# Where two strips' normalisation stands inside a step: ScalarE behind v_hi 1, GpSimd behind the seven v_lo

## The chip, the cores and the metric

The kernel runs on all 8 cores of one Trainium2 chip. The batch of 32 images is cut into 8 shares of 4 images; the cores do the same work on different images and exchange nothing. The metric is the device time in microseconds of the slowest core. All times in this document are microseconds unless marked ns; times in the trace count from the start of the span of the profiled core.

## The reference, cut to what matters

The input x is (32, 64, 112, 112) in float32. Two layers with a residual follow each other:

```
x = x + conv3x3(groupnorm(x), sign(w) * alpha)            # layer 0
h = w_in @ groupnorm(x)                                   # 64 -> 256 channels, per pixel
h = irfft2(rfft2(h in 8x8 patches) * fft_filt)            # a filter in each patch
h = depthwise_conv3x3(h, w_dw)                            # 256 channels
x = x + w_out @ (gelu(h[:128]) * h[128:])                 # layer 1, back to 64 channels
```

The first convolution's weights are +1 or -1 times a factor per channel. Group normalisation takes 32 groups of two channels over the whole image, so layer 1 of an image can start only when layer 0 of that image is complete.

## The kernel before, in words

**Tiling.** A core takes its 4 images as two pairs. The two images of a pair lie one above the other on the 128 partitions (2 x 64 channels). An image is cut into 14 strips of 8 rows. X holds the strips in SBUF; the sums of layer 0 and then of layer 1 are written back over them.

**Layer 0 for a strip.** ScalarE normalises the strip twice: `strip32` (L546) writes a float32 copy n32, `strip16` (L552) a float16 copy, the high half. GpSimd (POOL in the profile) subtracts the two in `low_strip` (L494): what float16 lost, the low half. SyncE then moves both halves into the ring S by four DMAs (`fold`, L403): two for the high half behind `act_shi`, two for the low half behind POOL's `pool_slo`, in this order. TensorE convolves S with the signs in `convolution` (L976), 36 matmuls or a few more per strip; since the taps reach one row further, the convolution of strip j waits until strip j + 1 lies in S (`folded(n, j + 1)`). VectorE adds the result to X (`convolved`, L757) and takes its statistics (`stats_1`, L765). n32 and the halves have two buffers each, so `strip32(j)` waits for the low half of strip j - 2 and `strip16(j)` until that strip was folded.

**Layer 1 for a strip.** It is a pipeline over steps, one strip per step. In step t of a pair: TensorE transposes strip t, transforms it (L987, L997), and widens the strip of the step before to 256 channels (`widened`, L1008); VectorE multiplies by the filter (`filtered`, L782); TensorE evaluates it at the nodes of a fast convolution (`evaluated`, L1022) in seven parts, numbered 0 to 6; VectorE weights each part into v32 (`weighted`, L792), which has three buffers; ScalarE rounds it to float16 (`high_nodes`, L587: **v_hi** 0 to 6); POOL makes the rest (`low_nodes`, L500: **v_lo** 0 to 6). `weighted` waits for the v_lo three parts before it. In the following step TensorE interpolates from v_hi and v_lo (`interpolated(third, half)`, L1039: three thirds of the columns, two halves of the channels); VectorE adds the rows carried from the strip above (`carried0`, L802, `carried1`, L810), ScalarE does `gelu` (L600) and keeps the edge rows (`keep0`, L605, `keep1`, L611), VectorE gates (`gated`, L824), TensorE projects (`projected`, L1052), VectorE adds to X (`residual`, L775), and SyncE stores the strip (L419).

**Order.** Every engine runs its instructions in the order in which they are written; semaphores tie the engines together. `image` is written once for each engine and lists, step by step, what that engine does. The first pair has 13 steps there, the second 14, and one more ends it: 28 steps in all.

**Two layers beside each other.** The strips of the second pair that layer 0 has not done when layer 1 of the first pair begins are done inside the first pair's steps (`more` is true only then). `NORM_STEPS` says which strips are normalised in which step: strips 9 and 10 in step 9, 11 and 12 in step 10, 13 in step 11. `conv_strips` says which are convolved: 8 and 9 in step 10, 10 and 11 in step 11, 12 and 13 in step 12. TensorE does these two convolutions in a row, behind `interpolated(0, 1)` and ahead of `interpolated(1, 0)`:

```
convolution(n + 1, first, SLOT[3])
pe.wait_ge(*gate_kept(*up, 0))
convolution(n + 1, second, SLOT[0])
```

Strip 8 (`EARLY`) is normalised in step 1 at a place of its own.

**Where the strips stand in a step before the change.** On ScalarE the first strip stands ahead of `gelu` 1 and v_hi 1, the second between v_hi 1 and v_hi 2. On POOL the first stands between v_lo 3 and v_lo 4, the second between v_lo 5 and v_lo 6. SyncE's order in a step is: the store of a finished strip, then the folds of that step's strips.

Of the kernel before, what the change touches and what calls it, by code (L numbers as in the profile page):

```python
# [99 lines left out]
def build(nc, x, conv_w, alpha, w_in, w_dw, filt, w_out, forward, pick, pair, apart, identity, nodes, taps, ext, out):  # L100
# [47 lines left out]
    NV = len(V_GROUPS)  # L148
# [23 lines left out]
    with ctx:  # L172
# [132 lines left out]
        def low_half(n, j):  # L305

            at = n * STRIPS + j
            return (dve_slo, at + 1) if at < FIRST else (pool_slo, at + 1 - FIRST)

        def folded(n, j):  # L310

            at = n * STRIPS + j
            if at < FIRST:
                return dma_fold[0], FOLD
            return dma_fold[at % 2], FOLD * (at // 2 + 1 - at % 2)

        def item(b, t, lag, prev, front):

            if t >= lag:
                return (b, t - lag) if front else None  # L320
            return (b - 1, t - lag + STRIPS) if prev else None
# [5 lines left out]
        def strip(n, s):  # L327
            return X[:, slot(n, s) * ROWS:(slot(n, s) + 1) * ROWS, :]
# [35 lines left out]
        def v_of(v, at):  # L364

            grp, side = V_GROUPS[at]
            k0, k1 = GROUPS[grp]
            return v[:, side, :, k0:k1, :] if side is not None else v[:, :, :, k0, :]

        def v32_of(b, s, at):  # L370

            whole = v32[:, v_buf(b, s, at)]
            return whole if V_GROUPS[at][1] is not None else whole.rearrange("q p s c -> q s p c")
# [100 lines left out]
        @block.gpsimd  # L474
        def _(pool):
            nc.gpsimd.memset(m_half[:], -0.5).then_inc(pool_zero, 1)
            for edge in (0, PITCH - 1):
                nc.gpsimd.memset(halves[:, :, :, :, edge:edge + 1], 0.0).then_inc(pool_zero, 1)
            pool.wait_ge(pool_zero, N_ZERO)

            def rstd_x(n):

                pool.wait_ge(dve_grpx, n * 4 + 3)
                nc.gpsimd.tensor_tensor(rstdx[n][:], vex[n][:], m_half[:], ALU.pow).then_inc(pool_rstdx, 1)

            def rstd_1(n):

                pool.wait_ge(dve_grp1, n * 4 + 3)
                nc.gpsimd.tensor_tensor(rstd1[:], ve1[:], m_half[:], ALU.pow).then_inc(pool_rstd1, 1)

            def low_strip(n, j):

                pool.wait_ge(act_shi, n * STRIPS + j + 1)
                nc.gpsimd.tensor_tensor(halves[:, j % 2, 1, :, 1:1 + W], n32[:, j % 2],  # L494
                                        halves[:, j % 2, 0, :, 1:1 + W], ALU.subtract).then_inc(pool_slo, 1)

            def low_nodes(b, s, at):

                pool.wait_ge(act_vhi, NV * (b * STRIPS + s) + at + 1)
                nc.gpsimd.tensor_tensor(v_of(v_lo, at), v32_of(b, s, at), v_of(v_hi, at), ALU.subtract).then_inc(pool_vlo, 1)  # L500

            def image(n, prev, front, more):

                for t in range(0 if n else 1, STRIPS if front else MID):
                    b, s = item(n, t, MID, prev, front)
                    strips = NORM_STEPS.get(t, ()) if more else ()
                    if more and t == GROUP1_STEP:
                        rstd_1(n + 1)
                    low_nodes(b, s, 0)
                    if more and t == FILL_STEP:  # L510
                        low_strip(n + 1, EARLY)
                    for at in range(1, 4):
                        low_nodes(b, s, at)
                    if strips:
                        low_strip(n + 1, strips[0])
                    low_nodes(b, s, 4)
                    low_nodes(b, s, 5)
                    if len(strips) > 1:
                        low_strip(n + 1, strips[1])
                    low_nodes(b, s, 6)  # L520

            rstd_x(0)
            for j in range(FIRST, STRIPS):
                low_strip(0, j)
            rstd_x(1)
            for j in range(len(EARLY_BANKS) - 1):
                low_strip(1, j)
            rstd_1(0)
            for j in range(len(EARLY_BANKS) - 1, FILL[0] + 1):
                low_strip(1, j)  # L530
            for j in range(FILL[0] + 1, EARLY):
                low_strip(1, j)
            for n in range(PAIRS + 1):
                image(n, n > 0, n < PAIRS, n + 1 < PAIRS)

        @block.scalar
        def _(act):
            def strip32(n, j):

                if n and j == 0:  # L540
                    act.wait_ge(dve_grpx, n * 4 + 4)
                if n and j == LATE_FROM:
                    act.wait_ge(dma_late, 16 * len(LATE_CHUNKS))
                if n or j >= 2:
                    act.wait_ge(*low_half(n, j - 2))
                nc.scalar.activation(n32[:, j % 2], strip(n, j), ACT.Identity, bias=nbx[n][:], scale=rstdx[n][:])  # L546

            def strip16(n, j):

                if n or j >= 2:  # L550
                    act.wait_ge(*folded(n, j - 2))
                nc.scalar.activation(halves[:, j % 2, 0, :, 1:1 + W], strip(n, j), ACT.Identity, bias=nbx[n][:],  # L552
                                     scale=rstdx[n][:]).then_inc(act_shi, 1)
# [35 lines left out]
            def gelu(b, s, third):  # L589

                i = b * STRIPS + s
                unit = YB * i + third
                r0, r1 = win_rows(s)
                if s:
                    act.wait_ge(dve_c0, c_count(b, s, third))
                else:
                    act.wait_ge(pe_y, UNITS * i + 2 * third + 1)
                if unit >= 2:
                    act.wait_ge(dve_y1, unit - 1)
                nc.scalar.activation(gel[:, unit % 2, :, r0:r1, :], y_of(b, s, third, 0)[:, :, r0:r1, :], ACT.Gelu).then_inc(act_y0, 1)  # L600

            def keep0(b, s, third):

                if s < STRIPS - 1:
                    nc.scalar.activation(carry[:, 0, third], y_of(b, s, third, 0)[:, :, P:EXT, :], ACT.Copy).then_inc(act_y0, 1)  # L605
# [7 lines left out]
            def image(n, prev, front, more):  # L613

                for t in range(0 if n else 1, STRIPS if front else MID):
                    b, s = item(n, t, MID, prev, front)
                    up = item(n, t, UP, prev, front)
                    strips = NORM_STEPS.get(t, ()) if more else ()
                    if up:
                        gelu(*up, 0)  # L620
                        keep0(*up, 0)
                    if front:
                        pixels(n, t, SLOT[3])
                    high_nodes(b, s, 0)
                    if up:
                        keep1(*up, 0)
                    if more and t == FILL_STEP:
                        strip32(n + 1, EARLY)
                        strip16(n + 1, EARLY)
                    if strips:  # L630
                        strip32(n + 1, strips[0])
                        strip16(n + 1, strips[0])
                    if up:
                        gelu(*up, 1)
                        keep0(*up, 1)
                    high_nodes(b, s, 1)
                    if len(strips) > 1:
                        strip32(n + 1, strips[1])
                        strip16(n + 1, strips[1])
                    high_nodes(b, s, 2)  # L640
                    if up:
                        gelu(*up, 2)
                        keep0(*up, 2)
                    high_nodes(b, s, 3)
                    if up:
                        keep1(*up, 1)
                    if front:
                        spectrum(n, t, SLOT[0])
                    if up:
                        keep1(*up, 2)  # L650
                    high_nodes(b, s, 4)
                    if front:
                        if t < STRIPS - 1:
                            normalise_patches(n, t + 1, True)
                        elif more:
                            normalise_patches(n + 1, 0, True)
                    high_nodes(b, s, 5)
                    high_nodes(b, s, 6)
# [24 lines left out]
            for n in range(PAIRS + 1):  # L683
                image(n, n > 0, n < PAIRS, n + 1 < PAIRS)
# [545 lines left out]
```

## Time and profile before

| what | value |
|---|---|
| median of 3 runs | 670.24 (669.81 to 672.68) |
| the profiled execution | 669.77 |
| its span on the slowest core, first to last instruction | 667.7 |
| spans of the eight cores | 659.8 to 667.7 |
| mean granted TensorE clock of the cores | 0.991 to 0.997 of full speed |
| v_lo (L500) | 196 of them, 415.1 busy, mean 2141 ns |
| low halves of strips on POOL (L494) | 26, 47.6 busy, mean 1832 ns |
| v_hi on ScalarE (L587) | 196, 204.0 busy, mean 1054 ns |
| convolution matmuls (L976) | 1068, 104.0 busy, 13.6 of idle ahead of them, 12.9 of it for the DMAs into S |
| DMAs into S | 104 of 114 KB and 4 of 228 KB, median 2.3 and 4.1 from issue to landing |

How to read it: the span is what one core's instructions cover, the time of the execution lies around it. An engine's busy time counts its instructions, not its waits. "Idle ahead" of a group is the time in which the engine had nothing to do just before an instruction of it, with the work that ended the wait. A plain step of layer 1 is 17.7 long (v_lo 0 of one step to v_lo 0 of the next, 258.32 to 276.03). The starts of v_lo 0 put step 9 at 276.03, step 10 at 298.1, step 11 at 324.2 and step 12 at 348.25.

### The profile page before, as it was taken

The page shows a single profiled execution, that of the slowest core. Times are in us where ns is not written, and L with a number is a line of the kernel's source. Part 1 is how long each engine was busy: PE and PEld are TensorE (multiplying, and loading weights), DVE is VectorE, ACT ScalarE, POOL GpSimd, SP SyncE. Part 2 cuts the span into 40 slices and gives each one's busy share as a digit, 9 for nine tenths or more (in the row PEclk, how much of TensorE's full clock was granted, in tenths as well). Part 3 has the DMA queues.
Part 4 walks back from the last instruction along what each step waited for, and adds up shares of the span by engine and source line. Part 5 has one row for each costly group of instructions (what it writes and reads, how often), then busy time and mean ns, then how long its engine had stood idle before and what let it go on. Part 6 is the DMA issues. An engine that isn't in the chain of part 4 may idle for free.

```text
span 667.7 us, 26419 instructions; the slowest of 8 cores (659.8 to 667.7 us)
## 1 busy us (share of the span) xinstructions
PE 599.0 (90%) x11784; PEld 369.5 (55%) x11784; DVE 576.1 (86%) x747; ACT 414.9 (62%) x576; POOL 465.1 (70%) x233
## 2 busy tenths in 40 slices
PE   0239999999999999899999899999999999999984
PEld 0125766556666555556566465556666666665642
DVE  4776876788999999878788999999999999999994
ACT  0125655447777777876465576677777777767752
POOL 0024543378888888695684688888888888788884
PEclk9998999999999999989999999999999999999999
DMA  8896754210000030120310000000000000000001
GB/s 265 283 240 182 197 122 100 57 30 4 26 30 30 31 140 30 44 72 16 86 44 3 29 30 30 34 27 30 30 31 30 29 6 29 30 30 31 30 29 60
DMA packets 17543, 43.17 MB, mean 65 GB/s; under 512 B 3254, under 2 KB 11288, under 8 KB 17432
## 3 DMA queue, kind: packets, MB, share of 16 engines
q1 hardware_dynamic: 17432, 41.50, 20.9%
q8 instruction: 93, 1.52, 0.9%
q14 instruction: 18, 0.15, 0.1%
HBM read 15.57 MB, written 12.85 MB: 43 GB/s over the span
## 4 chain that ended last, share of the span: by engine, by line
PE 40%; DVE 22%; POOL 15%; issue 8%; DMA 7%; ACT 5%; SPq 1%; DVEq 0%; ACTq 0%; POOLq 0%
POOL v_lo L500 14%; PE PS L1022 13%; PE PS L976 11%; DVE v L792 9%; PE PS L1039 7%; DVE hf L782 6%; PE PS L1008 6%; DMA S<-halves 4%; ACT v_hi L587 3%; DMA X<-in_x 3%; DVE X L775 2%; PE PS L1052 1%; POOL halves L494 1%; PE PS L997 1%; DVE PS L802 1%
## 5 line engine op out<-in xcount | busy, mean ns | idle before, releaser
L500 POOL TENSOR_TENSOR v_lo<-v,v_hi 128x1024 f16<-128x1024 f32 x196 | 415.1, 2141 | 111.5 <-ACT v_hi L587 111.4
L792 DVE TENSOR_TENSOR v<-PS,smul 128x1024 f32<-128x1024 f32 x196 | 233.3, 1216 | 13.3 <-POOL v_lo L500 10.5
L587 ACT ACTIVATE v_hi<-v 128x1024 f16<-128x1024 f32 x196 | 204.0, 1054 | 52.5 <-PE PS L1039 47.4
L1022 PE MATMUL PS<-hf,c_nodes 64*64 64x512 f32 (+1 forms) x1792 | 189.4, 548 | 1.1 <-DVE hf L782 1.1
L1039 PEld LDWEIGHTS PS<-c_ext,v_hi 64*128 64x128 f16 x3360 | 99.5, 93 | 47.9 <-DVE v L792 37.1
L1039 PE MATMUL PS<-c_ext,v_hi 64*128 64x60 f16 (+2 forms) x3360 | 111.1, 186 | 15.7 <-DVE v L792 8.4
L782 DVE TENSOR_TENSOR hf<-PS,mult 128x1024 f32<-128x1024 f32 (+1 forms) x112 | 120.8, 1081 | 1.2 <-PE PS L1008 1.2
L976 PE MATMUL PS<-S,csign 128*64 128x448 f16 (+2 forms) x1068 | 104.0, 355 | 13.6 <-DMA S<-halves 12.9
L1022 PEld LDWEIGHTS PS<-hf,c_nodes 64*64 64x64 f32 x1792 | 60.6, 132 | 97.4 <-issue 42.2
L1039 PE MATMUL PS<-c_ext,v_lo 64*128 64x60 f16 (+2 forms) x3360 | 110.4, 185 | 1.7 <-issue 1.7
L1008 PE MATMUL PS<-win_sb,xf 64*128 64x256 f32 x784 | 107.0, 396 | 1.3 <-DVE v L792 1.3
L1039 PEld LDWEIGHTS PS<-c_ext,v_lo 64*128 64x128 f16 x3360 | 98.4, 93 | 6.2 <-issue 1.9
L976 PEld LDWEIGHTS PS<-S,csign 128*64 128x64 f16 x1068 | 64.6, 114 | 51.7 <-issue 15.5
L494 POOL TENSOR_TENSOR halves<-n,halves 128x896 f16<-128x896 f32 x26 | 47.6, 1832 | 47.1 <-ACT halves L552 47.1
L1008 PEld LDWEIGHTS PS<-win_sb,xf 64*128 64x128 f32 x784 | 68.3, 187 | 19.8 <-issue 6.1
L824 DVE TENSOR_TENSOR g<-PS,gel 128x608 f32<-128x608 f32 (+2 forms) x84 | 66.2, 788 | 9.3 <-PE PS L1039 1.1
L600 ACT ACTIVATE gel<-PS 128x608 f32<-128x608 f32 (+2 forms) x84 | 56.4, 671 | 21.9 <-DVE PS L802 21.9
L567 ACT ACTIVATE xT<-PS 128x896 f32<-128x896 f32 x28 | 25.7, 917 | 67.3 <-PE PS L987 67.3
L552 ACT ACTIVATE halves<-X,norm 128x896 f16<-128x896 f32 x28 | 31.5, 1129 | 55.9 <-DVE norm L717 28.2
L757 DVE SCALAR_TENSOR_TENSOR X<-PS,alpha_sb,X 128x896 f32<-128x896 f32 x28 | 32.2, 1149 | 30.5 <-PE PS L976 30.2
L1052 PE MATMUL PS<-g,wout_sb 128*64 128x448 f32 (+2 forms) x224 | 49.5, 559 | 0.9 <-DVE v L792 0.5
L997 PE MATMUL PS<-c_fwd,xT 64*128 64x64 f32 x784 | 49.3, 274 | 0.0
(50 smaller groups left out, 395.2 us busy)
## 6 DMA issues: line engine op xcount, KB each, us to landing
S<-halves SPq DMA_DIRECT2D x104, 114.0 KB, 2.3
X<-in_x SPq DMA_DIRECT2D x12, 896.0 KB, 9.9
out_x<-X SPq DMA_DIRECT2D x23, 448.0 KB, 2.6
X<-in_x SPq DMA_DIRECT2D x4, 448.0 KB, 13.5
out_x<-X SPq DMA_DIRECT2D x3, 392.0 KB, 3.0
out_x<-X SPq DMA_DIRECT2D x2, 504.0 KB, 3.1
S<-halves SPq DMA_DIRECT2D x4, 228.0 KB, 4.1
hf<-in_x SPq DMA_DIRECT2D x1, 896.0 KB, 6.9
```

What stands on the lines that cost most here:

```text
L500: nc.gpsimd.tensor_tensor(v_of(v_lo, at), v32_of(b, s, at), v_of(v_hi, at), ALU.subtract).then_inc(pool_vlo, 1)
L587: nc.scalar.activation(v_of(v_hi, at), v32_of(b, s, at), ACT.Copy).then_inc(act_vhi, 1)
L600: nc.scalar.activation(gel[:, unit % 2, :, r0:r1, :], y_of(b, s, third, 0)[:, :, r0:r1, :], ACT.Gelu).then_inc(act_y0, 1)
L782: nc.vector.tensor_tensor(hf[:, :, k0:k1, :], PS[:, bank:bank + 2, 0:(k1 - k0) * C2].rearrange("p i (k c) -> p i k c", c=C2), mult[:].unsq ...
L792: nc.vector.tensor_tensor(v32[:, v_buf(b, s, at)], PS[:, bank:bank + 2, :].rearrange("p i (k c) -> p i k c", c=C2), smul[:].unsqueeze(1).u ...
L824: nc.vector.tensor_tensor(g[:, :, r0:r1, third * YC:(third + 1) * YC], y_of(b, s, third, 1)[:, :, r0:r1, :], gel[:, unit % 2, :, r0:r1, :] ...
L976: last = nc.tensor.matmul(PS[r * C:(r + 1) * C, bank + h, i0 * W:(i0 + m) * W], csign[:, tap, :], S[:, r, row:row + m, 1 + dx:1 + dx + W], ...
L997: last = nc.tensor.matmul(PS[:, bank + patch, k * P * P:(k + 1) * P * P], xT[own, k, :], c_fwd[own, own], start=True, stop=True)
L1008: last = nc.tensor.matmul(PS[:, bank + r, (k - k0) * C2:(k - k0 + 1) * C2], xf[half, k, :], win_sb[half, :], start=True, stop=True)
L1022: last = nc.tensor.matmul(PS[img * 64:(img + 1) * 64, bank + patch, col:col + (k1 - k0) * C2], c_nodes[own, which * 64:(which + 1) * 64], ...
L1039: last = nc.tensor.matmul(y_of(b, s, third, half)[:, img, :, col - third * YC:end - third * YC], v[rows, j % 2, j // 2 % 2, j // 4, half * ...
L1052: last = nc.tensor.matmul(PS[img * C:(img + 1) * C, bank + q, 0:(r1 - r0) * HALF_W], wout_sb[:], g[:, img, r0:r1, 1 + q * HALF_W:1 + (q + ...
```

## The change

In the three steps that normalise strips, ScalarE does both strips in a row behind v_hi 1, and POOL makes both low halves behind v_lo 6. In all other steps the order is the same as before: the lists of strips are empty there, and the seven v_lo come in the same order. The number of instructions, their sizes, the semaphores and the waits are unchanged. SyncE's code is unchanged too; its low-half DMAs wait for POOL's low halves wherever these stand.

```
 POOL, image():
                     low_nodes(b, s, 0)
                     if more and t == FILL_STEP:
                         low_strip(n + 1, EARLY)
-                    for at in range(1, 4):
+                    for at in range(1, NV):
                         low_nodes(b, s, at)
-                    if strips:
-                        low_strip(n + 1, strips[0])
-                    low_nodes(b, s, 4)
-                    low_nodes(b, s, 5)
-                    if len(strips) > 1:
-                        low_strip(n + 1, strips[1])
-                    low_nodes(b, s, 6)
+                    for j in strips:
+                        low_strip(n + 1, j)
 ScalarE, image():
-                    if strips:
-                        strip32(n + 1, strips[0])
-                        strip16(n + 1, strips[0])
                     if up:
                         gelu(*up, 1)
                         keep0(*up, 1)
                     high_nodes(b, s, 1)
-                    if len(strips) > 1:
-                        strip32(n + 1, strips[1])
-                        strip16(n + 1, strips[1])
+                    for j in strips:
+                        strip32(n + 1, j)
+                        strip16(n + 1, j)
                     high_nodes(b, s, 2)
```

## Rows read from the trace of the kernel before

**Rows 1.** The page: engines' busy time, share, instructions; granted clock in 40 slices, in tenths.
```profile
PE 599.0 (90%) x11784; PEld 369.5 (55%) x11784; DVE 576.1 (86%) x747; ACT 414.9 (62%) x576; POOL 465.1 (70%) x233
...
PEclk9998999999999999989999999999999999999999
```
**Rows 2.** Timeline of POOL, step 9: start, duration, engine, line, operation, count, [idle before].
```profile
284.03 4.22 POOL L500 TENSOR_TENSOR v_lo<-v,v_hi 128x1024 f16<-128x1024 f32 x2 [0.86 <-ACT v_hi L587]
288.22 1.83 POOL L494 TENSOR_TENSOR halves<-n,halves 128x896 f16<-128x896 f32 x1
...
294.20 1.83 POOL L494 TENSOR_TENSOR halves<-n,halves 128x896 f16<-128x896 f32 x1
```
**Rows 3.** The chain of waits, steps 9 to 12: start, duration, what.
```profile
296.56 3.52 DMA S<-halves
300.08 0.14 issue
300.21 3.63 PE PS L976 x36
...
321.90 7.06 PE PS L976 x84
...
347.01 6.91 PE PS L976 x72
```
**Rows 4.** Timeline of PE, steps 8 to 10.
```profile
264.57 0.18 PE L1039 MATMUL PS<-c_ext,v_hi 64*128 64x20 f16 x2
...
284.76 0.20 PE L1039 MATMUL PS<-c_ext,v_hi 64*128 64x20 f16 x2 [2.31 <-ACT carry L605]
...
296.34 3.62 PE L976 MATMUL PS<-S,csign 128*64 128x448 f16 x36
...
310.96 0.18 PE L1039 MATMUL PS<-c_ext,v_hi 64*128 64x20 f16 x2
...
315.06 1.13 PE L1008 MATMUL PS<-win_sb,xf 64*128 64x256 f32 x8 [0.44 <-DVE v L792]
```
**Rows 5.** Timeline of ScalarE, steps 9 to 11.
```profile
282.90 1.05 ACT L587 ACTIVATE v_hi<-v 128x1024 f16<-128x1024 f32 x1
...
287.77 1.05 ACT L587 ACTIVATE v_hi<-v 128x1024 f16<-128x1024 f32 x1
...
304.88 0.68 ACT L600 ACTIVATE gel<-PS 128x608 f32<-128x608 f32 x1 [4.45 <-DVE PS L802]
...
307.61 1.13 ACT L552 ACTIVATE halves<-X,norm 128x896 f16<-128x896 f32 x1
309.03 1.06 ACT L587 ACTIVATE v_hi<-v 128x1024 f16<-128x1024 f32 x1 [0.29 <-PE PS L1039]
...
334.14 1.06 ACT L587 ACTIVATE v_hi<-v 128x1024 f16<-128x1024 f32 x1 [2.33 <-PE PS L1039]
...
339.22 1.05 ACT L587 ACTIVATE v_hi<-v 128x1024 f16<-128x1024 f32 x1
```
**Rows 6.** Line 403, four DMAs from 290 to 293: issue in ns, time to landing.
```profile
L403 SPq DMA_DIRECT2D S<-halves x4: 461/568/928, 290.1 to 292.2; - x4
...
DMA to landing us min/median/max: 2.2/2.3/2.6
```
**Rows 7.** Timeline of DVE, steps 8 and 9.
```profile
266.58 1.22 DVE L792 TENSOR_TENSOR v<-PS,smul 128x1024 f32<-128x1024 f32 x1
...
283.27 1.22 DVE L792 TENSOR_TENSOR v<-PS,smul 128x1024 f32<-128x1024 f32 x1 [2.05 <-POOL v_lo L500]
```
**Rows 8.** Stretches: length, busy (count) of each engine, granted clock, DMA share, GB/s.
```profile
49.90:56.90 7.00, 6.96 (x44) 3.53 (x46) 0.51 (x1) 4.21 (x4) 3.66 (x2) 0.59 0.56 165
284.70:288.70 4.00, 3.94 (x66) 2.12 (x66) 2.43 (x4) 3.07 (x6) 4.00 (x3) 0.62 0.01 2
```
**Rows 9.** Timeline of PE, the first pair's convolutions early in the span.
```profile
49.94 16.71 PE L976 MATMUL PS<-S,csign 128*64 128x448 f16 x150 [3.87 <-DMA S<-halves]
68.01 4.21 PE L976 MATMUL PS<-S,csign 128*64 128x448 f16 x48 [1.36 <-DMA S<-halves]
```

## The prediction of the changed kernel's time

> **What bounds the kernel now.** I read the page's busy times first, then POOL's timeline around the three steps that the diff touches, then the chain of waits through them, and at last PE, ScalarE and VectorE at each place the chain names.
>
> PE is busy 90% of the span, DVE 86%, POOL 70%, ACT 62% [rows 1]: no engine has a whole step to spare, and only PE and DVE are near their end. `NORM_STEPS` gives strips to steps 9, 10 and 11 of the first pair alone (9 and 10; 11 and 12; 13), so three steps of 28 change. In POOL's timeline of step 9 v_lo 2 and 3 take 4.22 (2.11 each), a strip of 1.83 stands behind them (288.22), and another behind v_lo 5 (294.20) [rows 2]. The chain shows who needs these strips: behind the second one, which ends at 296.03, its transfer lands 3.52 after its issue, at 300.08, and at 300.21 PE starts 36 matmuls of 3.63 [rows 3]. These are the convolution of strip 9 in step 10, which needs strip 10 in S. PE's own rows say the same: the convolution of strip 8 starts at 296.34, right behind other work, and only strip 9's had to wait (0.25, from 299.96 to 300.21) [rows 3, 4]. So the low halves arrive now just as PE asks. Strips of step t are consumed by the convolutions of step t+1, which come behind some 11 us of PE work after `interpolated(2, 1)` (284.76 to 296.34 in step 9) [rows 4].
>
> **The change part by part.** No instruction is added or removed; five strip pairs on ScalarE and five on POOL move, and with POOL's the DMAs of S. SP issues each strip's low part behind `pool_slo`, so two of its four transfers move with it.
>
> *POOL in step 9, then the first wait.* On ScalarE v_hi 1 now precedes both strips, but v_hi 2 comes behind the same work as before, at 282.90 [rows 5], and so does everything up to v_hi 4 (287.77, ends 288.82). v_lo 2 and 3 therefore end at 288.25 as before [rows 2]. v_lo 4 then starts at 288.9 (v_hi 4), and three v_lo of 2.11 end at 295.2. Strip 9 follows, to 297.0 (1.8 from start to start of the next), strip 10 to 298.8. From the end of a strip on POOL to PE's start I count one issue of SP (0.57), a landing of 2.3 behind the second issue, and 0.14 of issue on PE [rows 3, 6]: 3.0. PE gets strip 9 at 300.05 and, by its order, needs it for the convolution of strip 8 at 296.34 [rows 4]: it stops 3.7. The second convolution finds its strip there: 298.8 and two further issues of strip 10's high part give a landing near 303, against 303.7 when the first convolution is done. The 0.25 of the old wait goes: **+3.45**. The price of the landing has two sides: 2.2 at best [rows 6], 3.52 as in the chain when a store stands behind [rows 3], so 3.3 to 4.7.
>
> *ScalarE in step 10.* Here the order costs. Strip 11 filled an idle stretch: the next row, gelu 1 at 304.88, shows 4.45 idle behind it, waiting for a VectorE add that waits for the convolutions [rows 5]. Now strip 11 stands behind v_hi 1, with strip 12. A strip takes two activations of 1.13 (307.61), of which 0.1 each overlaps with the next, so 2.06, and v_hi 2 had waited only 0.29 (309.03) [rows 5]: v_hi 2, gelu 2 and the carry behind it come 2.06 - 0.29 - 0.1 = 1.65 later. `interpolated(2, 1)` needs that carry; it started at 310.96 without idling [rows 4]. VectorE hides a part. In step 8 weighted 5 ended 3.23 after that start (264.57 to 267.80), in step 10 `widened` 1, which waits for it, came 4.10 after (315.06) [rows 4, 7]: 0.85 of other work lay between. So **+0.8**, with nothing and 1.65 as ends. In step 11, one strip of 2.06 fits into the 2.33 that v_hi 2 idles at 334.14 [rows 5]: nothing.
>
> *The second and third wait.* Step 10 has the same shape as step 9. From the start of `interpolated(2, 1)`: v_lo 3 ends 3.5 later (288.25 less 284.76 in step 9), three v_lo take 6.33, the first strip 1.8, the way to PE 3.0: 14.6. PE reaches the convolutions of step 11 10.94 after it (310.96 to 321.90 [rows 3, 4]), less the 0.85 hidden above: 10.1. PE stops **4.5** for strip 11. (What ScalarE's delay costs more, this wait costs less: together 14.6 + 1.65 - 10.94 = 5.3, however it is split.) In step 11 v_hi 4 is at 339.22, ends at 340.27 [rows 5]; v_lo 4 to 6 end at 346.67, strip 13 at 348.47, PE has it at 351.5, and the convolution of strip 12 stood at 347.01 [rows 3]: **+4.5**. Step 12's second convolution needs no new strip.
>
> *The clock.* A stop of PE is not paid by its length alone. After 2.31 of idling at 284.76 [rows 4] the granted clock has a mean of 0.62 over the 4.00 from 284.7: 1.5 of PE's time lost, some 3.0 of it being at the lower level (1.2 GHz for 2.4). After 3.87 of idling (49.94) it is 0.59 over 7.00: 2.85 lost, 5.7 at the lower level [rows 8, 9]. After 1.36 (68.01) 48 matmuls took 4.21, no slower each than 36 in 3.62 [rows 4, 9]. The three new stops, of 3.7 to 4.5, are longer than 2.31 and about as long as 3.87, so each costs 1.5 to 2.85 more; nearest in place is the lower row, nearest in length the higher, and I take 2.0: **+6.0**. ScalarE's 1.65 is nearer to 1.36: nothing.
>
> The Trainium skill, TensorE: Matmul & The Clock Gate, section HAM oscillation — how this bites in real kernels, tells of a kernel whose waits for DMA of 3 to 5 us were each followed by some 1.67 us at half rate. By that figure a stop here would cost an estimated 0.8 instead of 2.0, and the sum would be 3.6 lower; this case's trace shows longer stretches (3.0 and 5.7), and the trace decides.
>
> *What is gained.* v_hi 1 and v_lo 1 come 2.0 earlier in step 9, and the wait of 2.05 that weighted 4 has for v_lo 1 (283.27) goes [rows 7]. It is worth nothing: PE's next work, `interpolated(2, 1)`, waits for ScalarE's carry until 284.76 [rows 4], and that one doesn't move. The next late thing is this carry. Between the rows at 300.21 and 347.01 the chain has no piece of POOL [rows 3], so its freed time buys nothing in steps 10 and 11.
>
> *Sum.* 3.45 + 0.8 + 4.5 + 4.5 + 6.0 = 19.25 us on the profiled execution of 669.77 (span 667.7 and 2.07 around it): 689.0. The median of the runs is 0.47 above the profiled one: **689.5**. SP's stores wait behind the later folds, but no load and no convolution waits for those stores; only the end would, and the last store is far off.
>
> **The rivals.**
>
> *The waits come, the clock stays.* 13.25 alone: 683.5. For it: the clock of the 40 slices is under 9 tenths only in two of them [rows 1]. Against it: each stop is longer than 2.31.
>
> *Slack takes part of the waits back.* PE's wait for VectorE at `widened` 1 (0.44 at 315.06 [rows 4]) could vanish once VectorE has caught up during a stop, and POOL, drained by the stop, could bring the next strips as much sooner: 0.9 for each of three stops and no loss by the clock, 13.25 - 2.7: about 680.8. Against it: from each convolution on, the chain runs through PE itself [rows 3].
>
> *Faster.* POOL's seven v_lo without a gap would be worth something if the next step's start hung on v_lo 4 to 6. The price is the 2.05 of weighted 4 and the 0.25 before strip 9's convolution: 667.9. It decides from the point where both low halves of step 9 would be on POOL's output by 293.3, that is 3.0 ahead of 296.34: then no convolution waits. The rows put the first at 297.0, 3.7 too late [rows 2, 5], so v_lo 4 to 6 would have to be nearly free.
>
> *It doesn't matter.* If another transfer held the convolutions and the strips were early anyway, all would stay at 670. The wait at 300.21 names the strips' DMA, so hardly.
>
> **How the numbers follow.** Forecast 0.74 (its own range 684 to 695), clock stays 0.11, slack 0.08, faster 0.04, no change 0.03. Ends of the unknowns: waits from 12.95 (landing 2.2 three times) to 15.7 (3.52 behind the store in two of them), the clock from 0 to 8.55; that is 683.2 to 694.5 on the median; with a little of slack's case, 681.5 to 695. It leaves out faster, no change, most of slack and the tails. A measurement here can't tell a change under 0.5% from none (666.9 to 673.6): faster 0.04, same 0.03, slower 0.93.
>
> **What would show it.** In the profile after: POOL's strips of step 9 behind v_lo 6, the first ending 0.7 behind the old start of strip 8's convolution; PE idling 3.5 to 4.5 ahead of the first convolution of steps 10, 11 and 12, each time released by the DMA into S; the granted clock at 0.50 behind these; v_hi 2 of step 10 straight behind four strip activations, with PE idling some 1.6 at `interpolated(2, 1)`; weighted 4 of step 9 without its wait. The total of PE's waits for the DMA into S rises by 12. I am wrong if the first convolution of step 10 starts without idling, or if a step's later waits shrink by what its stop adds.

## The result: 2.4% slower, with three stops of TensorE ahead of the convolutions

The changed kernel takes 687.71 (median of four executions), the kernel before 670.16 beside it: a ratio of 1.0243, 95% interval 1.0219 to 1.0267, or 16.3. One of the four (754.82) had one die at a granted clock of 0.82; without it the median is 687.54, and the ratio leaves it out. The profiled execution took 685.47, its span 683.5 on core 3. The spans of the eight cores went from 659.8 to 667.7 before to 677.9 to 683.5, their median by 16.8; core 3 alone went from 665.8 to 683.5. The mean granted clock of the cores fell from 0.991 to 0.997 before to 0.978 to 0.987.

The rows below are of core 3 of the changed kernel; those of before are of core 0, the slowest in each. The page of the changed kernel, its busy times (share of the span, instructions) and the group of the convolution's matmuls (busy, mean ns | idle ahead, releaser):

```profile
PE 604.4 (88%) x11784; PEld 372.4 (54%) x11784; DVE 576.6 (84%) x747; ACT 415.5 (61%) x576; POOL 465.0 (68%) x233
...
L968 PE MATMUL PS<-S,csign 128*64 128x448 f16 (+2 forms) x1068 | 108.1, 365 | 22.7 <-DMA S<-halves 22.0
```

Against [rows 1] no engine is busier by more than 0.6 except TensorE (PE by 5.4, its weight loads, PEld, by 2.9), with the same 11784 matmuls: it ran part of them at a lower clock, as the stretches below show. The convolution group waits 22.0 for the DMAs into S instead of 12.9.

POOL's timeline of the changed kernel in step 9 (start, duration, engine, line, operation, count, [idle before]); it answers to [rows 2]:

```profile
283.05 4.22 POOL L500 TENSOR_TENSOR v_lo<-v,v_hi 128x1024 f16<-128x1024 f32 x2 [2.90 <-ACT v_hi L582]
287.92 6.34 POOL L500 TENSOR_TENSOR v_lo<-v,v_hi 128x1024 f16<-128x1024 f32 x3 [0.65 <-ACT v_hi L582]
294.22 3.61 POOL L494 TENSOR_TENSOR halves<-n,halves 128x896 f16<-128x896 f32 x2
```

Both low halves now stand behind v_lo 6, the first from 294.22, and 0.65 is all that POOL idles ahead of v_lo 4. The chain of waits follows the first strip of each step to its transfer (start, duration, what):

```profile
287.92 6.34 POOL v_lo L500 x3
294.26 1.80 POOL halves L494
...
296.59 2.30 DMA S<-halves
...
316.45 10.55 POOL v_lo L500 x5
327.00 1.81 POOL halves L494
...
329.33 2.26 DMA S<-halves
...
351.62 6.34 POOL v_lo L500 x3
357.96 1.80 POOL halves L494
...
360.28 2.31 DMA S<-halves
```

In [rows 3] the chain ran through PE from 300.21 to 347.01 without a piece of POOL. Now it leaves PE in each of the three steps, goes to POOL's v_lo 4 to 6 (in step 10, where v_hi 2 comes late, v_lo 2 to 6) and the strip behind them, and comes back to PE by a DMA of 2.3. The second strip of a step (10, 12) costs nothing more: the rows of both convolutions run on without a stop between them.

PE's rows with the stops that this makes, against [rows 4]:

```profile
283.77 0.20 PE L1031 MATMUL PS<-c_ext,v_hi 64*128 64x20 f16 x2 [2.38 <-ACT carry L600]
...
299.02 9.45 PE L968 MATMUL PS<-S,csign 128*64 128x448 f16 x72 [3.60 <-DMA S<-halves]
...
317.17 0.18 PE L1031 MATMUL PS<-c_ext,v_hi 64*128 64x20 f16 x2 [1.42 <-ACT carry L600]
...
331.73 8.50 PE L968 MATMUL PS<-S,csign 128*64 128x448 f16 x84 [2.70 <-DMA S<-halves]
...
362.72 8.21 PE L968 MATMUL PS<-S,csign 128*64 128x448 f16 x72 [4.43 <-DMA S<-halves]
```

Four stops are new: 3.60, 1.42, 2.70 and 4.43. The stop of 2.38 stood there before (2.31). The 72 matmuls of step 12 took 6.91 before and take 8.21 now. The stretches behind the four stops (length, busy (count) of each engine, granted clock, DMA share, GB/s), which answer to [rows 8]:

```profile
299.00:308.50 9.50, 9.48 (x80) 5.65 (x81) 2.30 (x3) 0.00 (x0) 0.91 (x1) 0.74 0.29 87
317.00:322.00 5.00, 4.83 (x70) 2.61 (x72) 3.22 (x5) 4.72 (x8) 5.00 (x3) 0.66 0.01 3
331.70:340.30 8.60, 8.57 (x94) 5.59 (x96) 2.31 (x3) 0.00 (x0) 0.96 (x1) 0.83 0.32 98
362.70:371.00 8.30, 8.28 (x82) 5.30 (x84) 2.31 (x3) 0.00 (x0) 0.00 (x0) 0.84 0.06 23
```

Length times what is missing to 1.00: 2.5, 1.7, 1.5 and 1.3 of PE's time lost. The second stretch is the surprise: it follows a stop of only 1.42.

ScalarE in step 10, against [rows 5]:

```profile
309.51 0.68 ACT L595 ACTIVATE gel<-PS 128x608 f32<-128x608 f32 x1 [12.05 <-DVE PS L794]
...
311.21 1.14 ACT L541 ACTIVATE n<-X,norm 128x896 f32<-128x896 f32 x1
...
314.30 1.13 ACT L547 ACTIVATE halves<-X,norm 128x896 f16<-128x896 f32 x1
315.32 1.05 ACT L582 ACTIVATE v_hi<-v 128x1024 f16<-128x1024 f32 x1
```

It idles 12.05 ahead of gelu 1, all through PE's stop and the two convolutions, and only then does the two strips in four activations from 311.21 to 315.43, with v_hi 2 right behind them, whose followers PE waits for.

From point to point on PE, before and after (starts of `interpolated(2, 1)`, and of the convolutions):

| stretch | before | after | more |
|---|---|---|---|
| `interpolated(2, 1)` of step 9 to the convolutions of step 10 | 11.58 | 15.25 | 3.67 |
| these two convolutions | 7.50 | 9.45 | 1.95 |
| from there to `interpolated(2, 1)` of step 10 | 7.12 | 8.70 | 1.58 |
| to the convolutions of step 11 | 10.94 | 14.56 | 3.62 |
| these two | 7.06 | 8.50 | 1.44 |
| to the convolutions of step 12 | 18.05 | 22.49 | 4.44 |
| these two | 6.91 | 8.21 | 1.30 |
| sum | 69.16 | 87.16 | 18.00 |

So the whole loss lies in these three steps. The table sets core 3 after against core 0 before. With each core set against itself, the same way, from `interpolated(2, 1)` of step 9 to the end of the last convolution, is 17.0 to 18.9 longer, 17.9 in the mean, and the whole span 17.3 in the mean. What differs from core to core is the split. The first wait is 2.27 to 3.60 long, the second 2.62 to 4.35 and the third 4.43 to 4.47. Behind the stop at `interpolated(2, 1)` of step 10 (1.40 to 1.42) the clock fell on six cores; on cores 6 and 7 it stayed at 1.00, and there the second wait is 4.35 and 4.31.

### The profile page after: what moved, and what is told of

Its sections match the earlier page's. It is cut to its first block, busy times and chain, and to the rows that moved or that the text cites. A ratio compares the mean times of both kernels' runs of the same rounds, so it can differ in the third digit from the quotient of the medians.

```text
span 683.5 us, 26419 instructions; the slowest of 8 cores (677.9 to 683.5 us)
## 1 busy us (share of the span) xinstructions
PE 604.4 (88%) x11784; PEld 372.4 (54%) x11784; DVE 576.6 (84%) x747; ACT 415.5 (61%) x576; POOL 465.0 (68%) x233
## 4 chain that ended last, share of the span: by engine, by line
PE 37%; DVE 21%; POOL 18%; issue 8%; ACT 7%; DMA 7%; SPq 1%; DVEq 0%; ACTq 0%; POOLq 0%
POOL v_lo L500 16%; PE PS L968 12%; PE PS L1014 12%; DVE v L784 9%; DVE hf L774 7%; PE PS L1031 6%; PE PS L1000 5%; ACT v_hi L582 4%; DMA S<-halves 4%; DMA X<-in_x 3%; DVE X L767 2%; POOL halves L494 2%; ACT halves L547 1%; DVE PS L794 1%; DVE g L816 1%
## 5 line engine op out<-in xcount | busy, mean ns | idle before, releaser
L968 PE MATMUL PS<-S,csign 128*64 128x448 f16 (+2 forms) x1068 | 108.1, 365 | 22.7 <-DMA S<-halves 22.0
L968 PEld LDWEIGHTS PS<-S,csign 128*64 128x64 f16 x1068 | 67.6, 117 | 62.0 <-issue 29.5
```

Source lines behind the costliest of these rows:

```text
L968: last = nc.tensor.matmul(PS[r * C:(r + 1) * C, bank + h, i0 * W:(i0 + m) * W], csign[:, tap, :], S[:, r, row:row + m, 1 + dx:1 + dx + W], ...
```

## The experiments

Times stand beside the kernel before, run on the same chip (668.97 for the first four, 669.47 and 668.88 for the next two pairs).

**POOL's half of the change alone.** ScalarE stands as before:

```
 ScalarE, image(), against the changed kernel:
+                    if strips:
+                        strip32(n + 1, strips[0])
+                        strip16(n + 1, strips[0])
                     if up:
                         gelu(*up, 1)
                         keep0(*up, 1)
                     high_nodes(b, s, 1)
-                    for j in strips:
-                        strip32(n + 1, j)
-                        strip16(n + 1, j)
+                    if len(strips) > 1:
+                        strip32(n + 1, strips[1])
+                        strip16(n + 1, strips[1])
```

> The POOL half of the change alone: both low halves behind v_lo 6, ScalarE's strips where they were before. Theory (PE waits for strips whose low halves now come last on POOL): the three waits ahead of the first convolution of steps 10, 11 and 12 stay, about 3.6, 4.4 and 4.4 us, each with a clock fall worth 1.3 to 2.2; PE's stop of 1.4 at interpolated(2, 1) in step 10 and the clock fall behind it go. Sum about +17, 687 us, as slow as the whole change. Rival (a good part of the loss is ScalarE's new order): without it the loss shrinks by at least the 1.4 of the stop and the 1.6 of its clock fall, 684.5 us or less.

Measured: 686.09, ratio 1.0246 (1.0215 to 1.0276). By the times, POOL's half costs all that the whole change costs. PE's rows of this kernel (core 3; line 971 is the convolution):

```profile
296.85 8.55 PE L971 MATMUL PS<-S,csign 128*64 128x448 f16 x72 [2.92 <-DMA S<-halves]
...
327.84 8.43 PE L971 MATMUL PS<-S,csign 128*64 128x448 f16 x84 [4.39 <-DMA S<-halves]
...
358.79 9.84 PE L971 MATMUL PS<-S,csign 128*64 128x448 f16 x72 [4.47 <-DMA S<-halves]
```

There is no stop at `interpolated(2, 1)` of step 10, and the second wait is 4.39 instead of 2.70. So most of what ScalarE's order costs in step 10 comes off the wait that follows: that one ends when POOL's strip lands, whenever PE arrives. What is left is that ScalarE's order puts this landing off. From the end of the first pair of convolutions to the start of the second it is 18.06 before, 22.44 here and 23.26 in the changed kernel: 0.8 for ScalarE's half, which is less than the two times can tell apart.

**ScalarE's half alone.** POOL stands as before:

```
 POOL, image(), against the changed kernel:
-                    for at in range(1, NV):
+                    for at in range(1, 4):
                         low_nodes(b, s, at)
-                    for j in strips:
-                        low_strip(n + 1, j)
+                    if strips:
+                        low_strip(n + 1, strips[0])
+                    low_nodes(b, s, 4)
+                    low_nodes(b, s, 5)
+                    if len(strips) > 1:
+                        low_strip(n + 1, strips[1])
+                    low_nodes(b, s, 6)
```

> The ScalarE half alone: both strips in a row behind v_hi 1, POOL's low halves in mid-step as before. Theory: no wait at all ahead of the first convolutions; what is left is PE's stop of 1.4 at interpolated(2, 1) in step 10 and the clock fall behind it (1.6), which no later wait hides now: +2 to +3, about 672.8 us. Rival (ScalarE's order is a good part of the loss): +5 or more, 675 us. Second rival (the stop is lost in VectorE's slack and the clock fall counts for nothing): within 1 us of the kernel before.

Measured: 671.64, ratio 1.0025 (1.0002 to 1.0047), so +1.7, just under what was expected; the interval, 0.1 to 3.1, doesn't rule out the second rival's "within 1". PE's row in step 10 (core 0):

```profile
314.82 0.20 PE L1036 MATMUL PS<-c_ext,v_hi 64*128 64x20 f16 x2 [1.41 <-ACT carry L605]
```

The stop is there, 1.41 long, with no long wait behind it to hide in. Ahead of the convolutions of this core PE waits no more than before. The clock fell behind the stop on two of the eight cores, this one and core 6, against six of eight in the changed kernel. On the other six PE comes sooner, and a wait of 0.38 to 0.48 for the DMA stands ahead of the second convolution of step 11.

**The first low half back.** The changed kernel, with POOL's first strip behind v_lo 3 again and the second left behind v_lo 6:

```
-                    for at in range(1, NV):
+                    for at in range(1, 4):
+                        low_nodes(b, s, at)
+                    for j in strips[:1]:
+                        low_strip(n + 1, j)
+                    for at in range(4, NV):
                         low_nodes(b, s, at)
-                    for j in strips:
+                    for j in strips[1:]:
                         low_strip(n + 1, j)
```

> The changed kernel, but a step's first low half goes back behind v_lo 3; only the second stays behind v_lo 6. Theory (what counts is that the first convolution's strip lands before PE arrives): steps 10 and 12 lose their first waits; the second convolutions of steps 10 and 11 wait about 1 us each; with ScalarE's stop and its clock fall about +5, 675 us. Rival (any low half behind v_lo 6 costs the same, since PE needs both strips in one row of convolutions): steps 10 and 11 keep 3.5 to 4.5 each with their clock falls, +11, 681 us.

Measured: 673.98, ratio 1.0071 (1.0042 to 1.0100), +4.75 where +5 was expected; the rival's +11 falls. PE's rows (core 7):

```profile
298.13 3.63 PE L972 MATMUL PS<-S,csign 128*64 128x448 f16 x36 [1.02 <-DMA S<-halves]
...
326.88 5.04 PE L972 MATMUL PS<-S,csign 128*64 128x448 f16 x42 [2.58 <-DMA S<-halves]
```

Both rows are second convolutions of their step: the first strip is in time, the second 1.02 and 2.58 late (about 1 was expected of each). Most of the loss is the place of the **first** low half: back ahead of three v_lo, 6.3 of POOL's time, it makes 11.5 of the 16.3 good.

**Keeping PE busy in the waits.** To weigh the clock by itself: the changed kernel, with matmuls thrown in ahead of the first convolution of each step, 34, 26 and 42 of them, whose sums are overwritten. They read rows of S that are already there:

```
+            def keep_warm(n, j, bank, count):
+                row = (n * H + j * ROWS) % RING
+                for k in range(count):
+                    r, h = k % 2, k // 2 % 2
+                    nc.tensor.matmul(PS[r * C:(r + 1) * C, bank + h, 0:TILE], csign[:, 4, :],
+                                     S[:, r, row:row + HALF_ROWS, 1:1 + W], ...)
...
                         pe.wait_ge(act_xT, n * STRIPS + t + 1)
+                        keep_warm(n + 1, first, SLOT[3], {8: 34, 10: 26, 12: 42}[first])
                         convolution(n + 1, first, SLOT[3])
```

> The changed kernel, with matmuls on old data put into the three waits (34, 26 and 42 of 448 columns, into the bank that the convolution behind them overwrites), so that PE has work while it waits. Theory (a stop costs its length and then the lower clock): the waits end when they ended, the granted clock stays at 1.00 through the three pairs of convolutions, which take 7.3 instead of 9.45, 8.5 and 8.2: about 4.7 us faster than the changed kernel, 683 us. Rival (the convolutions are slow behind a wait for another reason, as memory traffic of the folds, or the clock falls all the same): 687.5 us or more, up to 1 us above the changed kernel where the added matmuls overrun a wait.

Measured: 682.37, ratio 1.0201 (1.0163 to 1.0239): 2.8 less than the changed kernel where 4.7 was expected, and the intervals overlap, so the trace has to carry the reading. The convolutions of step 10, in PE's timeline (core 7):

```profile
303.80 7.05 PE L968 MATMUL PS<-S,csign 128*64 128x448 f16 x72
```

and the three stretches behind the waits (the granted clock is the last column but two):

```profile
303.80:311.30 7.50, 7.50 (x112) 4.46 (x112) 2.30 (x3) 0.00 (x0) 0.00 (x0) 1.00 0.32 100
334.00:341.80 7.80, 7.64 (x122) 5.22 (x122) 2.31 (x3) 0.00 (x0) 1.00 (x1) 1.00 0.36 108
365.10:372.60 7.50, 7.45 (x114) 4.60 (x114) 2.30 (x3) 0.00 (x0) 0.00 (x0) 1.00 0.00 2
```

The clock stays at 1.00, and 72 matmuls take 7.05 instead of 9.45. So the slow convolutions of the changed kernel come from PE's having stood still, not from the DMAs beside them, of which there are as many here (100 and 108 GB/s against 87 and 98). On cores 4 and 6 the thrown-in matmuls ran out 2.38 and 2.08 before the second wait ended, and there the clock is at 0.80 in the second pair; all other pairs of the eight cores ran at 1.00. In the mean of the cores the three pairs take 4.6 less than in the changed kernel. A part is given back, since two waits end later: the first by 0.9 (from `interpolated(2, 1)` of step 9) and the third by 1.2 (from the end of the second pair). The chain of waits in the third:

```profile
361.44 3.67 DMA S<-halves
```

The DMA into S that took 2.31 in the changed kernel takes 3.67 here. On all eight cores the low half's transfers in this wait land after 2.2 to 2.5 at best and 3.3 to 3.8 at worst, against 2.1 to 2.3 in the changed kernel.

**The same, away from S.** Do the thrown-in matmuls hold up the transfer because they read the tile that it writes?

```
-                                     S[:, r, row:row + HALF_ROWS, 1:1 + W], ...)
+                                     csign[:, 0:7, :].rearrange("p t o -> p (t o)"), ...)
```

> As the kernel with matmuls put into the three waits, but they read the signs csign on both sides and not the ring S. There the two DMAs that end the third wait took 2.2 to 3.8 to land instead of 2.2 or 2.3, and the wait ended 1.2 later. Theory (matmuls that read S hold up the DMAs that write S): landings back at 2.3, the third wait ends 1.2 sooner, 1 to 3 us faster than with the matmuls on S, ratio 1.016. Rival (PE's running as such, with the code that it fetches, holds them up): landings of 2.2 to 3.8 as before, ratio 1.020.

Measured: ratio 1.0206 (1.0174 to 1.0238). The two low-half DMAs of the third wait on core 0, first in the changed kernel:

```profile
DMA to landing us min/median/max: 2.2/2.2/2.3
```

then with thrown-in matmuls that read S (core 0):

```profile
DMA to landing us min/median/max: 2.5/3.2/3.8
```

and with thrown-in matmuls that read elsewhere (core 0):

```profile
DMA to landing us min/median/max: 2.5/3.1/3.7
```

That theory falls: off S the landing is as late. Nor is it PE's running as such. In the second wait PE ran through the whole of both low-half transfers on cores 2 and 7 of the run on S, and on core 4 of the run off S, and the last of them landed after 2.29, 2.27 and 2.31. The rival had also named the code that PE fetches, and there the trace shows something. The DMA queues in the third wait (packets, MB, share of 16 engines), core 7 with matmuls on S, 361 to 365.2:

```profile
q1 hardware_dynamic: 300, 0.68, 51.2%
q8 instruction: 1, 0.02, 1.8%
```

and core 3 of the changed kernel, 359.7 to 362.7, where this is the only queue:

```profile
q1 hardware_dynamic: 234, 0.50, 55.2%
```

One load of instructions, a packet of 16 KB that takes 1.24 from 362.58 on, runs beside the transfer that took 3.67. By the packets in the traces such a load, 0.90 to 1.76 long, runs beside the last transfer of the third wait on all eight cores of both runs with thrown-in matmuls, and on none of the changed kernel. So the late landing goes with a load of instructions that falls into the wait. That the thrown-in matmuls bring it there, since PE then goes on in its code, isn't shown.

**One strip a step.** If the lead of the strip over its convolution is what counts, spread the five strips over five steps, one each, well ahead of use. Steps 7 to 11 do strips 9 to 13; ScalarE does its strip ahead of `pixels` (behind gelu 0), POOL its low half ahead of v_lo 0, that is right behind the seven v_lo of the step before:

```
-    NORM_STEPS = {t: tuple(j for j in (EARLY + 2 * (t - CONV_FROM) + 3, EARLY + 2 * (t - CONV_FROM) + 4) if j < STRIPS)
-                  for t in range(CONV_FROM - 1, CONV_TO)}
+    NORM_STEPS = {t: (t + 2,) for t in range(CONV_FROM - 3, CONV_TO)}
 POOL, image(), against the changed kernel:
+                    for j in strips:
+                        low_strip(n + 1, j)
                     low_nodes(b, s, 0)
...
                         low_nodes(b, s, at)
-                    for j in strips:
-                        low_strip(n + 1, j)
 ScalarE, image():
                         keep0(*up, 0)
+                    for j in strips:
+                        strip32(n + 1, j)
+                        strip16(n + 1, j)
                     if front:
                         pixels(n, t, SLOT[3])
...
                     high_nodes(b, s, 1)
-                    for j in strips:
-                        strip32(n + 1, j)
-                        strip16(n + 1, j)
```

> One strip a step instead of two (strips 9 to 13 in steps 7 to 11), each at least a step ahead of its convolution; ScalarE does it ahead of pixels, where a plain step idles 2.16, POOL makes the low half ahead of v_lo 0, that is behind the seven v_lo of the step before, the same place in POOL's order as in the changed kernel. Theory (what the changed kernel pays for is the lead of the strip over its convolution, not POOL's place as such): no wait ahead of any convolution of steps 10 to 12, and step 9's stop of 2.3 at interpolated(2, 1) with its clock fall (1.5) goes as well: 3 to 4 us faster than the kernel before, ratio 0.995. Rival (a low half behind v_lo 6 delays v_lo 0 and with it weighted 3 of every such step): slower than the kernel before, +1 for each of five steps, ratio 1.007.

Measured: 664.71, ratio **0.9926 (0.9903 to 0.9948)**, 4.9 less than the kernel before: faster than both kernels. POOL's rows around step 9 of this kernel (core 7):

```profile
275.24 2.17 POOL L499 TENSOR_TENSOR v_lo<-v,v_hi 128x1024 f16<-128x1024 f32 x1
...
291.51 1.87 POOL L493 TENSOR_TENSOR halves<-n,halves 128x896 f16<-128x896 f32 x1
293.29 2.18 POOL L499 TENSOR_TENSOR v_lo<-v,v_hi 128x1024 f16<-128x1024 f32 x1
```

and all its engines from 276 to 292 (columns as above):

```profile
276.00:292.00 16.00, 16.00 (x338) 9.51 (x338) 15.26 (x20) 13.79 (x21) 14.57 (x8) 1.00 0.14 46
```

The same stretch of the kernel before:

```profile
276.00:292.00 16.00, 13.69 (x266) 8.64 (x266) 12.12 (x16) 14.14 (x20) 12.24 (x6) 0.89 0.11 25
```

Step 9, from v_lo 0 to v_lo 0, is 18.05 long (275.24 to 293.29) instead of 22.07 (276.03 to 298.1); PE is busy throughout, at a granted clock of 1.00, and does 338 matmuls where it did 266. By the trace, the gain (4.0 of the 4.9 in this step) is what two strips in step 9 had cost the kernel before: the 2.31 for which PE waited for ScalarE's carry [rows 4], and the clock behind that [rows 8]. From 276 to 360, which takes in all six convolutions, PE's longest stop is 0.44.

**Is the spreading enough?** The kernel before, with only the new `NORM_STEPS` line, each strip at the old first place:

> One strip a step as well, but at the first strip's places of the kernel before: ScalarE ahead of gelu 1, POOL between v_lo 3 and v_lo 4. Theory: the strip's 2.06 on ScalarE against the 1.44 that v_hi 2 idles in a plain step costs 0.6 in steps 7 to 9 at most; step 9's stop of 2.3 and its clock fall go: 2 to 4 us faster than the kernel before, ratio 0.9955, within 1.5 us of the other. Rival (POOL, 70% busy, can't take a strip in the middle of a plain step without delaying v_lo 4 to 6 and the next step): no faster than the kernel before.

Measured: 678.75, ratio 1.0132 (1.0108 to 1.0156). A clear miss, on the other side of no change; the rival, no faster than before, has the number. The trace names a cause that neither had. ScalarE's and PE's rows of step 8 (core 2; the stop is 1.44 to 5.49 over the eight cores):

```profile
267.99 1.13 ACT L545 ACTIVATE n<-X,norm 128x896 f32<-128x896 f32 x1 [5.61 <-DMA X<-in_x]
...
270.94 0.20 PE L1038 MATMUL PS<-c_ext,v_hi 64*128 64x20 f16 x2 [5.49 <-ACT carry L604]
```

and the chain ahead of them:

```profile
252.98 1.81 POOL halves L493
...
254.80 0.46 SPq L402
...
256.13 0.58 SPq L390
...
257.24 10.72 DMA X<-in_x
```

Strip 10 comes with the late load of the input (line 390, 10.72 long), and SyncE, which runs in order, issues it behind step 7's fold (line 402), which now waits for a low half in the middle of POOL's step. The expectation went by three engines and left out SyncE's queue. In the kernel above the low half stands ahead of v_lo 0, so the fold is through early: there SyncE issues the load at 240.80 (core 7), here at 256.13.

**The late load ahead of the fold.** The same kernel, SyncE's order changed in one step:

```
                         for chunk in LATE_CHUNKS:
                             load_x(n + 1, chunk, late=True)
+                        for j in NORM_STEPS[t - 1]:
+                            fold(n + 1, j)
...
-                        for j in NORM_STEPS.get(t, ()):
+                        for j in NORM_STEPS.get(t, ()) if t != LATE_STEP - 1 else ():
                             fold(n + 1, j)
```

> As the kernel with one strip a step at the old places, but SyncE issues the late loads of step 8 ahead of step 7's fold, which no longer stands between them. Theory (that kernel lost its time where ScalarE's strip 10 waited for a late load that stood on SyncE behind a fold waiting for POOL): its stop of 5.5 in step 8 and the clock fall behind it go, about 8 us faster than it. What is left is 0.3 and 1.1 of PE's waits in each of steps 7 to 9 against the 3.8 that step 9 gains: even with the kernel before, ratio 0.998 to 1.003, and slower than the kernel with the strips ahead of pixels and of v_lo 0 by 4 us. Rival (the places in mid-step cost the 9 us): ratio 1.008 or more.

Measured: ratio 1.0080 (1.0055 to 1.0105). The stop of 5.5 is gone, as said, but the rest is +5.4 where nothing was expected; the rival's 1.008, the places in mid-step, holds. PE's rows in step 8 of this kernel (core 6):

```profile
266.91 0.18 PE L1040 MATMUL PS<-c_ext,v_hi 64*128 64x20 f16 x2 [0.28 <-ACT carry L606]
268.75 3.61 PE L1023 MATMUL PS<-hf,c_nodes 64*64 64x512 f32 x24 [1.12 <-DVE v L793]
```

and the stretch around them:

```profile
266.50:273.50 7.00, 5.60 (x80) 2.93 (x78) 5.27 (x6) 5.33 (x9) 7.00 (x5) 0.76 0.00 0
```

By the order of the rows, the strip ahead of gelu 1 puts off v_hi 1, and with it v_lo 1 and the VectorE weighting that waits for it; PE stops twice, 1.4 in sum, and behind that the clock loses 1.7 (7.00 at 0.76). That happens in steps 7, 8 and 9 on cores 3, 6 and 7; on core 0 the clock stays at 1.00 there, and the same steps take 19.5 to 19.9, against 17.7 of a plain one. By the starts of v_lo 0 on core 6, steps 7 and 8 take 41.63 instead of two plain steps' 35.4, and steps 9 to 11 take 70.84 instead of 72.22: +4.85 of the +5.4. So one strip a step gains nothing at the old places, and gains 4.9 at the new ones; the new places with two strips a step weren't run.

## Why the prediction held, and where its steps missed

- **The direction and the path** are as worked out: the first convolution of each of the three steps waits for a strip that now stands behind v_lo 6. First wait: +3.45 said; 3.60 of stop on core 3, less the 0.25 of core 0 before: 3.35 (2.27 to 3.60 of stop over the eight cores). Third: 4.5 said, 4.43 measured. The way from POOL's strip to PE was put at 3.0; here it is 2.96 (296.06 to 299.02).
- **ScalarE in step 10 and the second wait: the sum held, but not the length of the wait.** Said: `interpolated(2, 1)` comes 1.65 later, with PE idling some 1.6 there, and the convolutions 14.6 behind it. Measured: 1.58 later, a stop of 1.42, and 14.56. Against before that is 5.3 said, "however it is split", and 5.20 measured. The wait in these 14.56 was to be 4.5, with PE ready 10.1 behind `interpolated(2, 1)`; it was 2.70, as PE was ready only after 11.86. On cores 6 and 7, where the clock stayed up, PE is ready after 10.2 and the wait is 4.35 and 4.31: of the 0.85 that VectorE was to hide 0.7 is there. The other 1.6 on core 3 is the clock, which the sum put at nothing here.
- **"ScalarE's 1.65 is nearer to 1.36: nothing" fell.** On six of the eight cores the clock fell there. On core 3 it has a mean of 0.66 over the 5.00 behind the stop of 1.42: 1.7 lost. It cost the total nothing, since PE was only on the way to a wait that POOL ends: from `interpolated(2, 1)` to the convolutions it is 14.56, and 14.6 was said, whatever PE does in between. A wrong step was hidden by the step behind it; that is luck of the place, since with ScalarE's half alone no such wait follows.
- **The clock was over-sized a little.** 2.0 for each of three stops was said; on core 3 the convolutions behind them are 2.2 (1.95, and the 0.25 of the old wait), 1.44 and 1.30 longer, 4.9 in sum instead of 6.0. On the eight cores the three pairs take 4.5 to 6.1 longer than at a clock of 1.00 (6.99, 7.00 and 6.85), 5.4 in the mean. Single stops went a little beyond both ends of the range (1.5 to 2.85): 1.30 here, and in the run of POOL's half alone the third pair took 9.84 instead of 6.91. The Trainium skill, TensorE: Matmul & The Clock Gate, section HAM oscillation — how this bites in real kernels, told of 1.67 at half rate behind each wait, which makes an estimated 0.8 per stop and 2.4 for three; the trace doesn't agree, at 4.9 on core 3.
- **"PE's waits for the DMA into S rise by 12" missed:** by 9.1 from slowest core to slowest core (12.9 to 22.0), by 10.5 on core 3 (11.5 to 22.0), because the second wait was 2.70 and not 4.5.
- **The gain that was costed at nothing is nothing.** Weighted 4 of step 9 no longer waits: [rows 7] shows 2.05 ahead of it, VectorE's timeline of the changed kernel nothing:

```profile
280.25 1.23 DVE L784 TENSOR_TENSOR v<-PS,smul 128x1024 f32<-128x1024 f32 x1
```

  The next work of PE, `interpolated(2, 1)`, still waits for ScalarE's carry, 2.38 against 2.31.
- **The sum.** 19.25 said; 18.00 in the table, 17.9 in the mean of the eight cores, 17.4 between the medians, 16.3 by the ratio. The forecast of 689.5 stands 2.0 above 687.54; the clock's term was 0.6 too high in the mean and 1.1 on core 3. The rivals "clock stays" and "faster" are out by the rows of the clock and of the stops. "Slack" is out too: VectorE's 0.44 at `widened` 1 is not what shrank the second wait, since without ScalarE's change it measured 4.39, and with it 4.35 and 4.31 on the cores whose clock stayed up.

## What to carry to other kernels

Work that feeds another engine through a DMA has a lead, and the change ate it: work out when the consumer asks, go back by the landing and the issue, and see whether the producer's in-order queue is through by then; each queue on the way counts, that of the engine that issues the DMAs too. Price a new stop of TensorE at its length plus what the clock loses behind it (1.3 to 2.9 here), and take waits in a row together, since one that ends at a fixed event swallows whatever delays PE ahead of it. Where two strips in a step cost, one strip a step, in five steps instead of three and at the seam between steps, cost next to nothing here.

## What the runs showed of the hardware that was not expected

- The granted clock fell behind stops as short as 1.40, and behind a pair of 0.28 and 1.12 (at 266.91 and 268.75); on some cores and not on others in the same execution (six of eight in the changed kernel, two of eight with ScalarE's half alone). In [rows 9] a stop of 1.36 had cost nothing. Even behind the 2.31 of step 9 in the kernel before it fell on seven cores (a mean of 0.50 to 0.65 over 4.00), and on core 5 stayed at 1.00. What decides it isn't shown.
- Matmuls whose results nobody uses, put into a wait, kept the clock at 1.00 through the pair of convolutions behind it, which then took 7.05 instead of 9.45, also where PE still stood for up to 1.67 at the end of the wait. Where it stood for 2.08 and 2.38 (cores 4 and 6), the clock was at 0.80.
- The last DMA into S (114 KB) of the third wait took 2.3 to land in the changed kernel, and 3.3 to 4.0 in the two runs in which a load of instructions of 16 KB ran beside it. Whether PE's matmuls read the tile that it writes made no difference.
